# A two-way Mamba layer with a gated MLP: the gate on channel-side z, centred output weights, input layernorms on ScalarE

## The edit

The product with silu(z) moves from sequence-side `acc` to the channel side: `z` is projected with channels on partitions, `acc` is transposed ungated, and VectorE multiplies the transposed bank with `z` into `gated_t`, which ScalarE copied before. The columns of `w_out` and `w_down` are centred once at the start, so that the two output layernorms only scale by rstd, and scale and residual addition become one operation. The two input layernorms are normalised by ScalarE as rstd x + shift with shift = -rstd mean. `NORM_GAP` places the transposes of the normalised tiles two slots later, and `LAGS` has ScalarE's part of `norm_x1` two slots later.

```diff
-NORM_GAP = {"norm_x1": (2, 3), "norm_in": (4, 3)}
+NORM_GAP = {"norm_x1": (2, 5), "norm_in": (4, 5)}
...
-    "act": {"": (4, {"conv_bwd": 2, "norm_x1": 2, "x_t": 2, "conv_fwd": 2, "z": 2})},
-    "dve": {"stats": (0, {}), "": (2, {"gate": 0, "up_proj": 0})},
+    "act": {"": (4, {"conv_bwd": 2, "norm_x1": 4, "norm_in": 4, "x_t": 2, "conv_fwd": 2, "z": 2})},
+    "dve": {"stats": (0, {}), "": (2, {"gate": 0, "up_proj": 0, "gated_t": 0})},
...
-ON_VECTOR = ("out_proj", "down_proj", "up_proj")
+ON_VECTOR = ("gated_t", "out_proj", "down_proj", "up_proj")
...
-        z = sb("z", [P, T, D_INNER])
+        z = sb("z", [P, J, L])
...
# ScalarE
+            def normalise(kind, count, src, into):
+                act.wait_ge(ln[kind]["rstd"], count)
+                act.activation(minus_rstds[:, :], rstds[kind][:, :], ACT.Copy, scale=-1.0).then_inc(ln[kind]["minus"], 1)
+                act.wait_ge(ln[kind]["minus"], count)
+                for t in range(T):
+                    last = act.activation(shifts[kind][:, t:t + 1], mean_vars[kind][:, t, 0:1], ACT.Copy, scale=minus_rstds[:, t:t + 1])
+                last.then_inc(ln[kind]["shift"], 1)
+                act.wait_ge(ln[kind]["shift"], count)
+                for t in range(T):
+                    last = act.activation(into(t), src(t), ACT.Identity, scale=rstds[kind][:, t:t + 1], bias=shifts[kind][:, t:t + 1])
+                last.then_inc(ln[kind]["normed"], 1)
...
                 elif name == "z":
-                    wait(act, gated, row.count(T, 0))
+                    if not row.first():
+                        emptied(act, row + -1, ("gated_t", arg))
                     use_table("silu")
                     f, done = read_bank(row, name, arg)
                     act.activation(z[:, arg, :], BANK(f), ACT.Silu).then_inc(done, 1)
-                elif name == "gated_t":
-                    f, done = read_bank(row, name, arg)
-                    act.activation(gated_t[:, arg, :], BANK(f), ACT.Copy).then_inc(done, 1)
...
# TensorE
+                    if row.first() and name == "out_proj":
+                        pe.wait_ge(w_centred, 2)
...
-                    last = products([(normed_t[:, k, arg * P:(arg + 1) * P], w_in[:, k, D_INNER:2 * D_INNER]) for k in range(K_MODEL)], span=share(K_MODEL))
+                    last = products([(w_in[:, k, D_INNER + arg * P:D_INNER + (arg + 1) * P], normed_t[:, k, :]) for k in range(K_MODEL)], span=share(K_MODEL))
                 elif name == "gated_t":
-                    pe.wait_ge(gated, row.count(T, T))
+                    pe.wait_ge(acc_made, row.count(SUMS, SUMS))
+                    pe.wait_ge(pool_acc_made, row.count(STEPS, STEPS))
...
# VectorE
+                dve.wait_ge(w_rest_loaded, 16 * 7)
+                dve.wait_ge(int_cast, 1)
+                for w, n, made in ((w_out, J, w_out_summed), (w_down, H, w_down_summed)):
+                    dve.tensor_reduce(w_sums[:, 0:n], w[:, :, :], mybir.AxisListType.X, ALU.add).then_inc(made, 1)
+                    dve.wait_ge(made, 1)
+                    last = dve.scalar_tensor_tensor(out=w[:, :, :], in0=w_sums[:, 0:n].unsqueeze(2).broadcast_to([P, n, D_MODEL]), scalar=-1.0 / D_MODEL,
+                                                    in1=w[:, :, :], op0=ALU.mult, op1=ALU.add)
+                    last.then_inc(w_centred, 1)
+                    dve.wait_ge(w_centred, 1 if w is w_out else 2)
...
-            def normalise(kind, count, src, into):
-                dve.wait_ge(ln[kind]["rstd"], count)
-                for t in range(T):
-                    last = dve.tensor_scalar(into(t), src(t), mean_vars[kind][:, t, 0:1], rstds[kind][:, t:t + 1], ALU.subtract, ALU.mult)
-                return last
...
-                elif name == "gate":
-                    emptied(dve, row, *[("z", t) for t in range(T)])
-                    dve.wait_ge(acc_made, row.count(SUMS, SUMS))
-                    for t in (*ON_DVE, ON_POOL):
-                        if t == ON_POOL:
-                            dve.wait_ge(pool_acc_made, row.count(STEPS, STEPS))
-                        dve.tensor_tensor(acc[:, row.parity, t, :], acc[:, row.parity, t, :], z[:, t, :], ALU.mult).then_inc(gated, 1)
+                elif name == "gated_t":
+                    f = Fill(row, name, arg)
+                    emptied(dve, row, ("z", arg))
+                    dve.wait_ge(bank_filled, f.filled())
+                    dve.tensor_tensor(gated_t[:, arg, :], BANK(f), z[:, arg, :], ALU.mult).then_inc(bank_emptied[f.bank], 1)
...
-                    for k, t in enumerate(tiles):
-                        last = dve.tensor_scalar(rows(k), rows(k), mean_vars[kind][:, t, 0:1], rstds[kind][:, t:t + 1], ALU.subtract, ALU.mult)
-                    last.then_inc(ln[kind]["scaled"], 1)
                     if name == "out_proj":
                         dve.wait_ge(x1_loaded, row.count(16, 16))
-                    dve.wait_ge(ln[kind]["scaled"], count)
-                    two = x1[:, 2 * arg:2 * arg + 2, :].rearrange("p t d -> p (t d)")
-                    dve.tensor_tensor(two, BANK(f), two, ALU.add).then_inc(bank_emptied[f.bank], 1)
+                    for k, t in enumerate(tiles):
+                        last = dve.scalar_tensor_tensor(out=x1[:, t, :], in0=rows(k), scalar=rstds[kind][:, t:t + 1], in1=x1[:, t, :],
+                                                        op0=ALU.mult, op1=ALU.add)
+                    last.then_inc(bank_emptied[f.bank], 1)
```

More of the change, by code:

```diff
@@ L299, in build @@
         marker = sb("marker", [P, 1])
+        w_sums = sb("w_sums", [P, H])
         x = sb("x", [P, T, D_MODEL])
@@ L308, in build @@
         rstds = {k: sb(f"rstd_{k}", [P, T]) for k in LAYERNORMS}
+        shifts = {k: sb(f"shift_{k}", [P, T]) for k in ("in", "x1")}
+        minus_rstds = sb("minus_rstds", [P, T])
         xc = sb("xc", [P, 2, J, L])
@@ L341, in build @@
         reset_made = sem("reset_made")
+        w_out_summed, w_down_summed, w_centred = map(sem, ("w_out_summed", "w_down_summed", "w_centred"))
         h_t_made, acc_made = map(sem, ("h_t_made", "acc_made"))
@@ L348, in build @@
         dtx_made = sem("dtx_made")
-        gated = sem("gated")
-        ln = {k: {e: sem(f"ln_{k}_{e}") for e in ("stats", "mean", "log", "rstd", *(("normed",) if k in ("in", "x1") else ("scaled",)))}
+        ln = {k: {e: sem(f"ln_{k}_{e}") for e in ("stats", "mean", "log", "rstd", *(("minus", "shift", "normed") if k in ("in", "x1") else ()))}
               for k in LAYERNORMS}
@@ L577, in rstd_of @@
                 act.activation(rstds[kind][:, tiles], log_vars[kind][:, tiles], ACT.Exp, scale=-0.5).then_inc(ln[kind]["rstd"], 1)
+            def normalise(kind, count, src, into):
[9 more added lines that the diff above has]
+                last.then_inc(ln[kind]["normed"], 1)
             def piece(row, name, arg, part):
                 if name in ("norm_in", "norm_x1"):
-                    rstd_of(name[5:], row.count(1, 1), slice(0, T))
+                    kind, count = name[5:], row.count(1, 1)
+                    rstd_of(kind, count, slice(0, T))
+                    normalise(kind, count, lambda t: (x if kind == "in" else x1)[:, t, :], (lambda t: x[:, t, :]) if kind == "in" else normed)
                 elif name in ("out_proj", "down_proj"):
@@ L859, in piece @@
                         return
-                    normalise("in", row.count(1, 1), lambda t: x[:, t, :], lambda t: x[:, t, :]).then_inc(ln["in"]["normed"], 1)
                     if row.i is None and row.number == 0:
@@ L903, in piece @@
                         moments("x1", row.count(1, 1), lambda t: x1[:, t, :], range(T))
-                        return
-                    normalise("x1", row.count(1, 1), lambda t: x1[:, t, :], normed).then_inc(ln["x1"]["normed"], 1)
                 elif name == "up_proj":
```

## The program it belongs to

```python
def attn(u):                                    # on layernorm(x)
    xz = u @ in_proj_w.T
    x_in, z = jnp.split(xz, 2, axis=-1)
    y_fwd = branch(x_in, z, fwd_...)
    y_bwd = branch(x_in[:, ::-1], z[:, ::-1], bwd_...)[:, ::-1]
    return (y_fwd + y_bwd) @ out_proj_w.T

def branch(x_in, z, ...):
    xc = silu(causal_conv(x_in))
    dt, B, C = split(xc @ xp_w.T)
    dt = softplus(dt @ dt_w.T + dt_b)
    # over the sequence: h = exp(dt * A) * h + (dt * xc) * B
    #                    y = sum over states of h * C, + D * xc
    return y * silu(z)

def ffn(x):
    return (silu(x @ wg.T) * (x @ wu.T)) @ wd.T   # int weights times 1/127

x = x + layernorm(attn(layernorm(x)))
x = x + layernorm(ffn(layernorm(x)))
```

## Baseline

| | us |
|---|---|
| median of three executions | 2104.6 |
| the profiled execution, its own time | 2106.03 |
| its span | 2104.2 |
| VectorE (DVE) busy | 1867.8 (89%) |
| GpSimd (POOL) busy | 1591.1 (76%) |
| TensorE (PE) busy | 1584.2 (75%) |
| ScalarE (ACT) busy | 1388.8 (66%) |
| VectorE: scans, 512 of 2279 ns | 1166.6 |
| VectorE: sums of states, 765 of 730 ns | 538.4 |
| ScalarE: copies of the transposed gated tiles, 32 of 589 ns | 17.4 |
| ScalarE: scaled copies of 128 x 512, 256 of 682 ns | 174.6 |

### Profiler output for the unedited kernel

One profiled execution on the slowest core, in us unless ns is written; L12 is line 12 of the kernel. 1 busy time (PEld: TensorE's weight loads), 2 busy tenths in 40 slices (PEclk: granted clock), 3 DMA queues, 4 the chain that ended last, 5 costly groups with the idle time before them and its releaser, 6 DMA issues. The chain is left out here.

```text
span 2104.2 us, 23553 instructions
## 1 busy us (share of the span) xinstructions
PE 1584.2 (75%) x6976; PEld 1006.6 (48%) x6976; DVE 1867.8 (89%) x1907; ACT 1388.8 (66%) x2008; POOL 1591.1 (76%) x844
## 2 busy tenths in 40 slices
PE   6777677787768877778677877778777787767567
PEld 2454454444535444454443545445454454545454
DVE  3999898997999989899899988999899997989973
ACT  3778756768576685767767586675767768576531
POOL 2988977788777886688777887778877888777840
PEclk9989778899988998899889998899998899889558
DMA  3111011011111111011111112111111011111100
GB/s 115 56 35 41 31 61 31 27 54 41 46 31 36 46 46 44 28 46 40 42 41 30 49 33 56 36 30 47 31 50 42 25 56 41 36 30 36 50 15 10
DMA packets 55568, 86.42 MB, mean 41 GB/s; under 512 B 7954, under 2 KB 21522, under 8 KB 55444
## 3 DMA queue, kind: packets, MB, share of 16 engines
q1 hardware_dynamic: 55444, 84.92, 13.5%
HBM read 80.18 MB, written 4.72 MB: 40 GB/s over the span
## 5 line engine op out<-in xcount | busy, mean ns | idle before, releaser
L486 POOL TENSOR_TENSOR drive<-dtx,b_wide 128x1024 f32<-128x1024 f32 x512 | 1206.2, 2360 | 280.7 <-DVE h L791 280.2
L791 DVE TENSOR_TENSOR_SCAN h<-decay,drive 128x1024 f32<-128x1024 f32 x512 | 1166.6, 2279 | 60.2 <-issue 55.4
L655 PE MATMUL h_t<-ident,h 128*128 128x128 f32 x4096 | 641.2, 302 | 321.3 <-DVE acc L815 295.2
L546 ACT ACTIVATE decay<-dt,a_neg 128x511 f32<-128x511 f32 x1024 | 661.4, 681 | 311.3 <-DVE h L791 308.2
L655 PEld LDWEIGHTS h_t<-ident,h 128*128 128x128 f32 x4096 | 518.1, 156 | 630.4 <-DVE h L791 478.9
L815 DVE SCALAR_TENSOR_TENSOR acc<-h_t,c_nat,acc 128x512 f32<-128x512 f32 x765 | 538.4, 730 | 55.4 <-PE h_t L655 53.4
L505 POOL TENSOR_TENSOR acc<-acc,h_scaled 128x512 f32<-128x512 f32 x255 | 324.5, 1272 | 16.5 <-ACT h_scaled L560 16.5
L560 ACT ACTIVATE h_scaled<-h_t,c_nat 128x512 f32<-128x512 f32 x256 | 174.6, 682 | 220.2 <-PE h_t L655 202.3
L693 PE MATMUL banks<-wide,conv_diag 128*128 128x512 f32 x512 | 255.0, 618 | 26.0 <-ACT dt L623 19.6
L532 ACT ACT_TABLE_LOAD x183 | 234.8, 1283 | 3.2
L517 POOL TENSOR_TENSOR dtx<-dt,xc 128x512 f32<-128x512 f32 x64 | 80.8, 1269 | 146.2 <-ACT dt L623 146.2
(11 more groups left out here) (75 smaller groups left out, 1034.9 us busy)
## 6 DMA issues: line engine op xcount, KB each, us to landing
b_wide<-b_rows SPq DMA_DIRECT2D x256, 256.0 KB, 3.2
x<-in_u SPq DMA_DIRECT2D x16, 512.0 KB, 5.1
out<-x SPq DMA_DIRECT2D x16, 256.0 KB, 2.2
w_in<-in_in_proj_w SPq DMA_DIRECT2D x1, 1024.0 KB, 6.0
acc<-in_w_gate SPq DMA_DIRECT2D x1, 768.0 KB, 6.8
acc<-in_w_up SPq DMA_DIRECT2D x1, 768.0 KB, 8.4
h<-in_w_down SPq DMA_DIRECT2D x1, 768.0 KB, 9.8
w_out<-in_out_proj_w SPq DMA_DIRECT2D x1, 512.0 KB
```

The lines of the kernel that those rows point to most:

```text
L486: pool.tensor_tensor(drive[:, at:at + 2, :], dtx[:, r, j:j + 2, :], b_wide[:, step % B_RING, :].unsqueeze(1).broadcast_to([P, 2, L]), ALU. ...
L546: act.activation(decay[:, slot % RING, lo:lo + L - 1], dt[:, r, j, lo:lo + L - 1], ACT.Exp, scale=a_neg[:, r, j, n:n + 1]).then_inc(decay_ ...
L655: last = pe.transpose(h_t[:, number % 2, j * P:(j + 1) * P], h[:, step % 2, j, t * P:(t + 1) * P], ident[:, :])
L791: dve.tensor_tensor_scan(pair(h[:, step % 2], j), pair(decay, bank), pair(drive, slot % DRIVES), 0.0, ALU.mult, ALU.add).then_inc(scan_mad ...
```

## Forecast, written ahead of the run

The 128 scan slots of a row, carried by VectorE, set the pace. Terms -78 + 26 + 10 - 4 = -46 us gave 2059 us, range 2030 to 2088.

## On the chip

New time over old: 0.9819, so faster.

The changed kernel takes 2067.5 us (median of four, 2064.56 to 2069.2) against 2104.3 us (2103.54 to 2105.23) before: ratio 0.9819, 95% interval 0.9807 to 0.9831, about 37 us less. The profiled execution took 2069.2 us and spans 2067.4 us.

A forecast was written before the change was run, and what follows sets the result against it.

The forecast's parts named there:

- VectorE's net busy time, -78 us: On VectorE: 129.9 us leave; gate products (22 us) and fused multiply-adds (about 30 us) come; net about 78 us less.
- Waits at the gate product, 26 us: VectorE waits at each of 32 new gate products for TensorE's transposes into the bank, 0.8 us each, 26 us.
- Delayed decays from ScalarE's burst, 10 us: Bursts of four shifts and four normalisations on ScalarE, roughly 3 us twice a row, delay decays: 10 us allowed.
- the ring of decays: Buffered decays from ScalarE, said to cover about two scans, so only 10 us of delay was allowed.
- The drained end, 4 us less: At the drained end: no separate gate or scaling pass, but a longer first normalisation; 4 us less.
- The slower way, transposes two slots later pushing against the row's end: Next row's projections and dt pushed late; first scans of seven rows wait some 8 us each; about 2160 us; slower 0.10.

The follow-up runs named there:

- the short burst: Changed kernel without negated rstd and shifts, and after the first row only one of four tiles normalised on ScalarE: 2024.8 us, ratio 0.9613.

## Review

### Why the prediction was right, and where two of its terms were not

The prediction said 2059 us (2030 to 2088) and faster; the median is 2067.5 us, about 37 us faster. The direction held, and about half of what left VectorE came off the time. That the sum came out near is luck: the waits at the gate product were put 24 us too high, the cost of ScalarE's burst some 50 us too low, and the gate and the centring gained about 20 us that no term held (the last two are estimates, worked out below).

**The main cause.** The gate on channel-side z, with the centred weights, gave the gain, and the input normalisations on ScalarE took a third of it back, because ScalarE does them in a burst that holds up the decays and copies behind it. With the normalisations left on VectorE the kernel took 2051.2 us, 54 us under the kernel before; with only the normalisations moved it took 2124.0 us, 19 us over it. Together -35.6 us, and the whole change measured about -37.

**VectorE's net busy time, -78 us: held.** It fell from 1867.8 to 1791.9 us, so by 75.9, with 6.0 us for centring the weights. Most of those fell into VectorE's idle time before the first scan, as forecast: its wait for the first decay went from 25.0 to 21.0 us. The rows that the prediction names for this do not show that wait. The gate product takes 680 ns where 0.69 us was put, the fused scale and addition 475 ns within 0.4 to 0.54 us.

**Waits at the gate product, 26 us: missed.** The step took the hidden-layer product's wait as the pattern for the new one. The gate product waited 2.2 us, all of it in the drained end. In the rows TensorE transposes into the two banks while VectorE is still in a scan and a sum. The chain became shorter rather than longer: before, TensorE stood 3.40 us in a row for the gate on VectorE, then a ScalarE copy followed; in one row the output projection came 20.9 us after the row's first decay reset before (1057.04 less 1036.11), and 15.7 us after it now (1037.73 less 1022.03). TensorE's timeline, before and then after:

```profile
1047.11 1.06 PE L729 MATMUL banks<-ident,acc 128*128 128x128 f32 x8 [3.40 <-DVE acc L879]
...
1057.04 1.32 PE L693 MATMUL banks<-w_out,wide 128*128 128x256 f32 x5 [1.84 <-ACT wide L632]
```
```profile
1029.47 0.60 PE L748 MATMUL banks<-ident,acc 128*128 128x128 f32 x4
1030.95 0.66 PE L748 MATMUL banks<-ident,acc 128*128 128x128 f32 x4 [0.88 <-ACT acc L633]
...
1037.73 1.10 PE L711 MATMUL banks<-w_out,wide 128*128 128x256 f32 x4 [0.57 <-DVE wide L897]
```

The old gate also read two tensors of SBUF beside GpSimd's products, at 989 ns on the mean, 679 in the median and 2117 at the most; the new one reads a bank and `z`, at 680 and never over 692. The Trainium skill, SBUF — State Buffer, section "SBUF: two separate sides", says that VectorE and GpSimd share a pair of ports as an exclusive lock, taken by a VectorE operation with two SBUF inputs or in a two-port mode. By that page a normalisation on VectorE in a two-port mode would be held up beside GpSimd too, and the trace agrees: the one of the input tile took 399 ns at the least and 2126 ns at the most.

**Delayed decays from ScalarE's burst, 10 us: far too small.** The prediction priced the burst at roughly 3 us twice a row, which was near (with log and rstd it measures 3.7 us), and trusted the ring of decays to hide most of it. It did not: what was taken out of the burst came off the time in full, and a little more. Without the shifts the kernel took 2048.1 us, 19 us less for 16.6 us less of ScalarE; with one tile of four normalised and no shifts 2024.8 us, 43 us less for 37.0 us less. The whole move gave back about 61 us, as an estimate: with the normalisations back on VectorE and the old placements the kernel took 16.3 us less, though VectorE was busy 44.5 us longer, if all of these count.

The cost came in two places. Ahead of the MLP the burst stands before copies of z and decays. In one row a scan waited 2.58 us for its decays and a sum 3.16 us for TensorE; with the short burst the scan did not wait and the sum waited 1.39 us. This stretch gave 26.3 of the 43 us. At the next row's input tile ScalarE was busy 23.81 of 29.5 us before the change (81%) and 26.82 of 30 us after it (89%), and VectorE stood 4.86 us for a hidden-layer product; this stretch gave 8.7 us. Moving the burst there four slots later did not help (2071.0 us): the wait of 4.86 us became one of 2.97 us there and one of 3.03 us before a scan. Nor is ScalarE all of that wait: with the short burst 2.98 us of it stayed, behind four of TensorE's up-projection products that took 3.78 us.

The price of the parts could have been had beforehand. The Trainium skill, ScalarE: Activation LUTs, section "What ACT_TABLE_LOAD costs", gives an activation a start of 186 ns, 93 ns more for each operand that is a column, and 0.833 ns an element. By that page a shift would take about 280 ns and a normalisation of 256 columns about 585 ns, as estimates; the trace agrees with 283 and 590 ns. In the burst the four shifts took 0.85 us and the four normalisations 2.07 us, though a shift touches one column and a normalisation 256.

**The drained end, 4 us less: held.** From the last sum of states to the end of the span took 68.3 us before and takes 62.6 us, 5.7 us less.

**The slower way, transposes two slots later pushing against the row's end: did not come.** With the old placements the changed kernel took 2064.2 us, 3 us less, so the new ones cost little.

What stays open: why the gate and the centring together gained 54 us for 31.4 us less VectorE work (1867.8 against 1836.4), some 20 us more than that work and a shorter end make. The waits for state transposes, 53.4 us before and 39.9 us with the gate and the centring alone, may account for 13.5 us of the other 23, and the drained end, 68.3 us before and 61.8 us there, for up to 6.5, part of which is VectorE work already counted. The gate and the centring were not run apart.

Open too is the share of TensorE's clock. No run holds it fixed, and its mean over the span moved with the time: 0.881 of full speed before, 0.865 to 0.874 with the normalisations alone moved (the lower the clock of one execution, the longer its time, from 2119.7 to 2127.7 us), 0.891 after the change, 0.899 with the short burst, for the same 6976 products. The burst is what was edited, so it is the cause; part of its cost may be products at the lower clock rather than waits for ScalarE itself.

### What to carry to other kernels

Before moving work to the engine with the lowest busy share, look at the place into which it falls: ScalarE was busy 66% of the span and 81% of one of the two stages, and the moved work cost its full length. The share alone does not tell it: in the other stage ScalarE was busy 20.39 of 26.07 us (78%) before, and shortening the moved work gave more there. Look also at which instructions stand behind the moved work in its engine's order, and who waits for them. Take several moves apart in separate runs, since one may carry the gain and another lose part of it.

### What the runs showed of the hardware

- A column operation on ScalarE is not free: 283 ns for 128 x 1, against 590 ns for 128 x 256 in the same burst.
- The normalisation of the input tile on VectorE took 399 ns or up to 2126 ns for the same 128 x 256 tile. In one row the four began at 1132.39, while the GpSimd product below was running, and together took 4.04 us; in the drained end, with no GpSimd product beside them, four of the MLP's took 1.38 us. On GpSimd the next drive waited 3.16 us for the scan behind them. GpSimd's timeline before:

```profile
1132.00 2.36 POOL L486 TENSOR_TENSOR drive<-dtx,b_wide 128x1024 f32<-128x1024 f32 x1 [0.91 <-DVE h L791]
1134.32 1.31 POOL L505 TENSOR_TENSOR acc<-acc,h_scaled 128x512 f32<-128x512 f32 x1
1138.80 2.36 POOL L486 TENSOR_TENSOR drive<-dtx,b_wide 128x1024 f32<-128x1024 f32 x1 [3.16 <-DVE h L791]
```

- A change of ScalarE's table costs 1.28 us each time, 183 + 45 + 22 + 16 + 1 loads in either kernel; in the changed kernel, a load begins at 1118.67 and its activation at 1119.97.
- After a pause TensorE's products took twice as long. In the changed kernel four up-projection products that began at 1120.62, behind a pause of 3.37 us, took 3.74 us at a granted clock of 0.50, the lower of its two levels (1.2 GHz); the next four, at 1125.93, took 1.88 us at 1.00, the higher one (2.4 GHz). From 1117.00 to 1120.60 TensorE had been busy 0.25 us, at a mean granted clock of 0.55.
